# ScalarE's share of a layer norm moved from chunk c+3 to chunk c+2, with a new order of GpSimd's work

## The edit

ScalarE normalises its two tiles of chunk c+2 after unit 3c+2, where it took those of chunk c+3. GpSimd's list for chunk c was power of c+3, low part, shift and tiles of c+3, low part; it is now tiles of c+2, low part, power and shift of c+3, low part. The operations and their sizes are the same, and so are the other engines' lists.

```diff
-                if n % HID == 2 and n // HID + 3 < CHUNKS:
-                    normalise2_half(n // HID + 3)
+                if n % HID == 2 and 3 <= n // HID + 2 < CHUNKS:
+                    normalise2_half(n // HID + 2)
...
-            def normalise2(c):
+            def shift_of_x1(c):
+                half = slice(c * TILES + 2, (c + 1) * TILES)
                 pool.wait_ge(rstd2_done, c + 1)
-                if c >= 3:
-                    half = slice(c * TILES + 2, (c + 1) * TILES)
-                    pool.tensor_tensor(shift2[:, half], negmean2[:, half], rstd2[:, half], ALU.mult).then_inc(shift2_done, 1)
-                for t in range(TILES if c < 3 else 2):
+                pool.tensor_tensor(shift2[:, half], negmean2[:, half], rstd2[:, half], ALU.mult).then_inc(shift2_done, 1)
+
+            def normalise2(c, tiles):
+                pool.wait_ge(rstd2_done, c + 1)
+                for t in range(tiles):
...
             for c in range(3):
                 rstd_of_x1(c)
-                normalise2(c)
+                normalise2(c, TILES)
...
             for c in range(LAST):
+                if 3 <= c + 2 < CHUNKS:
+                    normalise2(c + 2, 2)
+                hidden_low_part(HID * c + 1)
                 if c + 3 < CHUNKS:
                     rstd_of_x1(c + 3)
-                hidden_low_part(HID * c + 1)
-                if c + 3 < CHUNKS:
-                    normalise2(c + 3)
+                    shift_of_x1(c + 3)
                 hidden_low_part(HID * c + 2)
```

## What the kernel has to compute

```
def xattn(q, k, v):                       # causal
    scores = einsum('bqd,bkd->bqk', q, k) * 128 ** -0.5
    return einsum('bqk,bkd->bqd', softmax(where(tril, scores, -inf)), v)

def ffn(x):                               # w* = integers / 127
    return (silu(x @ wg.T) * (x @ wu.T)) @ wd.T

x = x + tanh(g_xattn) * xattn(layernorm(x), ctx, ctx)
x = x + tanh(g_ffn)   * ffn(layernorm(x))
```

## The kernel as it stood

| | before |
|---|---|
| median time | 85.13 us |
| profiled execution: time, span | 83.63 us, 81.8 us |
| busy: TensorE, VectorE, GpSimd, ScalarE | 82%, 68%, 65%, 65% of the span |
| chain that ended last | PE 33%, DVE 23%, POOL 16%, ACT 13%, issue 10% |
| VectorE in a chunk of the second stage: product of a unit (x3), y (x2), bn (pair), moments, x1T_lo | 0.68, 0.475, 0.75, 0.24, 0.60 us |
| GpSimd in a chunk: power, low part (x2), shift, two tiles | 1.01, 1.16, 0.17, 0.88 us |
| TensorE transposes of x1n start at | 38.98, 44.88, 50.78, 56.69, 62.59, 68.11 us |
| mean granted clock | 0.996 of full speed |

### Its profile

The page is one execution under the profiler, slowest core; times in us unless marked ns, Lnnn a source line. Parts: engine busy times, 40 slices in busy tenths (PEclk is TensorE's granted clock), DMA queues, the critical chain, the costliest instruction groups (busy, mean ns, idle before and its releaser), DMA issues.

```text
span 81.8 us, 1999 instructions
## 1 busy us (share of the span) xinstructions
PE 66.9 (82%) x696; PEld 46.9 (57%) x696; DVE 55.8 (68%) x156; ACT 52.8 (65%) x142; POOL 53.1 (65%) x82
## 2 busy tenths in 40 slices
PE   0999799999997639928979969969969989999930
PEld 0997678656564423406737638538538467677920
DVE  1296676889879998694396495594693693874640
ACT  6002997999997995960991982973964964855000
POOL 5379899579759899419479479479479466082000
PEclk9999999999999999999999999999999999999998
DMA  2999999999300000000000300301202103012033
GB/s 16 327 252 350 352 411 391 386 384 391 122 4 0 0 12 0 0 0 0 0 0 0 136 0 1 127 0 49 79 0 99 37 0 128 0 40 96 0 128 128
DMA packets 5195, 9.10 MB, mean 111 GB/s; under 512 B 705, under 2 KB 1089, under 8 KB 5185
## 3 DMA queue, kind: packets, MB, share of 16 engines
q1 hardware_dynamic: 5184, 8.98, 30.8%
HBM read 6.88 MB, written 2.10 MB: 110 GB/s over the span
## 4 chain that ended last, share of the span: by engine, by line
PE 33%; DVE 23%; POOL 16%; ACT 13%; issue 10%; DVEq 1%; ACTq 0%; POOLq 0%
PE ps_v L297 8%; POOL hT_lo L574 8%; DVE bn L462 7%; PE ps_v L183 7%; POOL rstd L558 6%; DVE x L454 6%; PE ps_t L194 4%; ACT act_g L375 3%; ACT x1n L390 3%; PE ps_s L209 2%; PE ps_v L233 2%; PE ps_s L252 2%; DVE vareps L468 2%; PE ps_s L253 2%; DVE hT_whole L482 2%
## 5 line engine op out<-in xcount | busy, mean ns | idle before, releaser
L574 POOL TENSOR_TENSOR hT_lo<-hT,hT_hi 128x512 f16<-128x512 f32 x14 | 16.2, 1158 | 9.6 <-ACT hT_hi L384 9.6
L350 ACT ACTIVATE probs<-ps_s,negmax,rstd 128x64 f32<-128x64 f32 x32 | 12.5, 402 | 0.6 <-DVE negmax L437 0.6
L558 POOL TENSOR_TENSOR rstd<-vareps,minus_half 128x4 f32<-128x4 f32 x8 | 8.1, 1007 | 6.1 <-DVE negmean L469 6.1
L454 DVE SCALAR_TENSOR_TENSOR x<-ps_v,rrec,x_sb 128x128 f32<-128x128 f32 x32 | 9.0, 345 | 2.7 <-PE ps_v L233 2.4
L390 ACT ACTIVATE x1n<-x,shift,rstd 128x128 f32<-128x128 f32 x10 | 4.5, 496 | 9.5 <-POOL shift L564 9.5
L567 POOL TENSOR_SCALAR x1n<-x,negmean,rstd 128x128 f32<-128x128 f32 x22 | 9.8, 460 | 0.3
L384 ACT CAST hT_hi<-hT 128x512 f16<-128x512 f32 x14 | 8.6, 613 | 0.9 <-DVE hT L482 0.8
L297 PE MATMUL ps_v<-wd_half,hT_hi 128*128 128x128 f16 x56 | 7.8, 220 | 1.6 <-POOL hT_lo L574 1.6
L297 PEld LDWEIGHTS ps_v<-wd,hT_whole 128*128 128x128 f32 x64 | 8.3, 191 | 1.0
L342 ACT ACTIVATE xcT<-ps_t 128x512 f32<-128x512 f32 x8 | 4.8, 602 | 5.8 <-PE ps_t L194 5.7
L553 POOL TENSOR_TENSOR rstd<-vareps,minus_half 128x4 f32<-128x4 f32 x8 | 8.1, 1012 | 0.7
(11 more groups left out here) (65 smaller groups left out, 160.6 us busy)
## 6 DMA issues: line engine op xcount, KB each, us to landing
x_sb<-in_x SPq DMA_DIRECT2D x8, 256.0 KB, 5.9
keys<-in_keysT SPq DMA_DIRECT2D x8, 256.0 KB, 6.6
values_sb<-in_vals SPq DMA_DIRECT2D x8, 256.0 KB, 7.3
out_y<-y SPq DMA_DIRECT2D x8, 256.0 KB, 2.0
wg_int<-in_w_gate SPq DMA_DIRECT2D x1, 192.0 KB, 8.6
wu_int<-in_w_up SPq DMA_DIRECT2D x1, 192.0 KB, 7.9
wd_int<-in_w_down SPq DMA_DIRECT2D x1, 192.0 KB, 7.9
gates_in<-in_gates SPq DMA_DIRECT2D x1, 1.0 KB, 4.2
```

The lines of the kernel that those rows point to most:

```text
L350: op = act.activation(probs[:, c % 2, t, :], ps_s[c % 2][:, t * S:(t + 1) * S], ACT.Exp, scale=rstd1[:, i:i + 1], bias=negmax[:, c, t:t + ...
L454: op = dve.scalar_tensor_tensor(out=x1[:, c, a, :, j], in0=ps_v[c % 2][j][:, a * P:(a + 1) * P], scalar=rrec[:, c, t:t + 1], in1=x_sb[:, c ...
L558: pool.tensor_tensor(rstd2[:, i], vareps2[:, i], minus_half[:, 0:TILES], ALU.pow).then_inc(rstd2_done, 1)
L574: pool.tensor_tensor(hT_lo[:, m % 4], hidden(n), hT_hi[:, m % 4], ALU.subtract).then_inc(h_lo_done, 1)
```

## Timing with the edit

New time over old: 0.9517, so faster.

| | before | after |
|---|---|---|
| median time of the comparison | 84.69 us (10 runs, 83.08 to 86.03) | 79.65 us (11 runs, 79.17 to 81.83) |
| ratio | | 0.9517, 95% interval 0.9478 to 0.9557 |
| profiled execution: time, span, mean granted clock | 83.63, 81.8 us, 0.996 | 80.86, 79.1 us, 0.973 |
| chain that ended last | PE 33%, DVE 23%, POOL 16%, ACT 13% | PE 69%, DVE 18%, ACT 4%, POOL 1% |
| TensorE's transposes of x1n start at | 38.98, 44.88, 50.78, 56.69, 62.59, 68.11 us | 40.25, 45.31, 50.35, 55.40, 60.46, 65.34 us |

In some executions of either kernel the mean granted clock is 0.95 to 0.98 and the time 1.7 to 2.3 us longer on average, and the ratio compares executions without that.

The account below looks back on a forecast made before the run. The prediction took a 5.90 us ring through GpSimd, ScalarE and VectorE to bound the feed-forward stage; cut, five chunks of 5.1 us save 29.1 - 25.5 = 3.6 us, so 85.13 - 3.6 = 81.5 us, range 80.6 to 82.9.

Parts of the forecast that it names:

- the ring: Feed-forward stage: GpSimd's power, low part and shift, ScalarE's same-chunk tiles, then SiLUs and VectorE's work close in 5.90 us; change cuts it.
- the limit behind it: Feed-forward chunk once the ring is cut: each engine's own work, TensorE 4.88 us, with imperfect hand-overs estimated at 5.1 us.
- VectorE as nearly full: VectorE's work per feed-forward chunk: durations sum to 4.6 us, about 4.9 us with its waits.
- the second low part and ScalarE's tiles would not bind: Feed-forward chunk: second low part ends about 0.5 us ahead of its down product, ScalarE's tiles about 0.5 us ahead of transposes.
- The slower case named there: Second low part and ScalarE's tiles hold down products and transposes: 0.3 us over 5.90 in each of five chunks, 86.6 us.
- 5.1 us for each of five chunks: Feed-forward intervals: four of 5.90 us and one of 5.52 us become five of 5.1 us.
- a gain of 3.6 us: Saving over the five feed-forward intervals, 29.1 - 25.5 us; nothing changes before the first or behind the last.
- 85.13 us as the number to subtract from: Whole kernel's time before the change, from which the forecast took the 3.6 us.
- the predicted 81.5: Whole changed kernel's forecast time in us, 85.13 - 3.6; faster by over 2% was given 0.92.

## Afterwards

### Why the prediction had the mechanism right and the time wrong

**Main cause of the outcome.** The kernel before was held by a ring through three engines: power, low part and shift on GpSimd, then ScalarE's two tiles of that same chunk, then the SiLU, VectorE's product, statistics and moments, and the next power. One turn took 5.90 us, more than the 4.88 us that TensorE needs. The change lets ScalarE use a shift that was computed a chunk earlier; the ring opens, and the chunk takes 5.05 us. With ScalarE's two lines of the change alone the kernel ran at 0.9515 of the time before, and with the whole change at 0.9517. With GpSimd's new order alone it ran at 1.0349, with a ring of 6.51 us. With the shift merely taken ahead of the low part in the kernel before, the chunk took 5.02 us.

**Right: the ring as the limit, and the direction.** The prediction read the ring from the chain of waits and gave the limit behind it as TensorE's 4.88 us plus imperfect hand-overs. Both are borne out: the one hand-over that cost time was TensorE's wait for VectorE's low part of the transposed tiles, 0.17 us per chunk.

**Wrong, at no cost: VectorE as nearly full.** The prediction added VectorE's durations to 4.6 us per chunk, about 4.9 us with waits, as a second reason for 5.1 us. VectorE was busy for 4.17 us of a chunk of 5.04 us: neighbouring instructions overlap a little in the trace, so a sum of durations is too long (a product of 0.69 us at 47.01 was followed by the next instruction at 47.61). VectorE's place in the order counted, and not its total work.

**Right: the second low part and ScalarE's tiles would not bind.** The prediction gave each about 0.5 us to spare. One second low part of after ran until 47.33 us, ahead of its down products at 47.92 (0.6 us). The first of ScalarE's tile pairs ended at 44.53 us, ahead of its transposes at 45.31 (0.8 us). The slower case named there, 86.6 us, did not come about.

**Mis-sized: 5.1 us for each of five chunks, a gain of 3.6 us.** Four intervals measured 5.05 us and the fifth 4.88, since VectorE has no moments left to take ahead of the low part in that chunk. The gain of these intervals was 29.13 - 25.09 = 4.04 us, so this term was 0.4 us short. Taking VectorE's low part ahead of the moments in every chunk gave 4.88 us for all and brought the kernel to 0.9387 of the time before.

**Wrong: 85.13 us as the number to subtract from.** This is the larger error, about 1.7 us. The 85.13 us were the median of two executions, 84.88 and 85.38 us. In later series the kernel before took 82.97 to 83.73 us in all nine executions with a mean granted clock of 0.992 or more, and 85.0 to 86.2 us in all nine with 0.953 to 0.979. By their times the first two belong with the second group (84.88 us lies 0.1 us below it and over 1 us above the first); their clocks are not on record. The profiled execution, 83.63 us with a clock of 0.996, belongs to the first, and stood in the table before the prediction: it was 1.25 us faster than the faster of the two timed ones. That difference asked for two bases, and for a range that holds both. From 83.4 us the measured gain leads to 83.4 - 4.0 = 79.4 us; the changed kernel measured 79.2 to 79.7 us at the full clock. From 85.13 us the predicted 81.5 would have been 81.1 with the right gain, and the changed kernel does take 80.9 to 81.8 us in executions in which the clock falls. The forecast was, without saying so, of those.

### What to carry to other kernels

When the chain of waits passes through several engines again and again, add up one turn of the ring and compare it with the busiest engine's own work per turn. Here two edits that brought the turn below that work did equally well, and each gained most of what there was (chunks of 5.05 and 5.02 us, against 4.88 us at best): using a value that is one iteration older, and taking one unrelated operation out of the ring's way. Look at each half of a reordering by itself, as here one half brought everything and the other alone cost 2.9 us. Before subtracting a gain, hold the profiled execution's time and granted clock against the timed runs: if they disagree by more than the runs do, the base is in doubt.

### What the runs showed of the hardware

The granted clock fell to half for about three microseconds in the middle of the same program in some executions and not in others. The windows of the changed kernel, where it fell (stretch, its length, busy us and instructions of TensorE, its weight loads, VectorE, ScalarE and GpSimd, then the granted clock, DMA share and GB/s):

```profile
28.00:30.00 2.00, 1.34 (x22) 0.86 (x20) 1.85 (x8) 2.00 (x8) 1.90 (x5) 1.00 0.02 4
30.00:32.00 2.00, 1.11 (x4) 0.67 (x5) 1.90 (x9) 0.97 (x6) 1.72 (x4) 0.59 0.00 0
32.00:34.00 2.00, 2.00 (x10) 0.61 (x12) 0.53 (x3) 1.61 (x2) 1.66 (x4) 0.55 0.00 0
```

The middle of it by the microsecond:

```profile
30.00:31.00 1.00, 0.11 (x1) 0.14 (x2) 0.90 (x5) 0.97 (x6) 0.83 (x2) 0.69 0.00 0
31.00:32.00 1.00, 1.00 (x4) 0.53 (x3) 1.00 (x5) 0.00 (x0) 0.90 (x3) 0.50 0.00 0
32.00:33.00 1.00, 1.00 (x5) 0.39 (x4) 0.53 (x3) 0.61 (x2) 1.00 (x3) 0.50 0.00 0
```

The windows of two microseconds of the kernel before, in an execution where it did not:

```profile
28.00:30.00 2.00, 1.24 (x22) 0.76 (x20) 1.85 (x8) 2.00 (x8) 1.90 (x5) 1.00 0.06 12
30.00:32.00 2.00, 1.12 (x6) 0.57 (x6) 1.90 (x9) 1.16 (x7) 1.72 (x4) 1.00 0.00 0
32.00:34.00 2.00, 2.00 (x25) 1.12 (x24) 1.15 (x6) 1.97 (x3) 1.65 (x4) 1.00 0.00 0
```

Both traces show nearly the same work ahead of the 30th microsecond, and TensorE idle for 1.24 and 1.32 us just before its first gate product at 30.9 us; one falls to 1.2 GHz there and the other stays at 2.4 GHz. Behind it, the transposes that before has at 38.98 us start at 38.45 to 38.98 us in the three traces of this case without a fall and at 40.17 to 40.88 us in the five with one. With 14 small products put into that idle time, which left 0.41 us of it in the one trace taken, the clock still fell in five executions of six, as often as in the changed kernel beside them, so an idle stretch of 1.24 us is not needed for it. No trace of a filled execution with the fall was taken. The Trainium skill, "TensorE: Matmul & The Clock Gate", Part 1, says that the clock gate has two levels, half and full, and that the number of products at the lower one differs from run to run of the same kernel, by where the gate stands when the kernel starts. The rows agree on the levels, with windows of one microsecond at 0.50 and longer ones at 1.00; the difference between executions shows here in the middle of the kernel. What decides between the executions was not settled here.
